# The band table of a mixing stage with its pole-channel index innermost: stationary operands read with a step of 16 elements

## Chip, core and metric

The kernel runs on one core of a Trainium2 chip. The metric is the device time of one execution in microseconds (us). The kernel before took 8625.83 us, the median of 2 runs (8625.47 and 8626.19).

## What is computed

The input x has 32 samples of 16 channels of 256x256 pixels. Two layers follow each other, each adding to its own input. Layer 0 normalises x in groups of channels, mixes four 3x3 convolution kernels per sample by a small attention over pooled values, and convolves. Layer 1 normalises again and applies a Laplace neural operator. What matters here is its first half:

```python
alpha = jnp.fft.fft2(x, axes=(-2, -1))
A = 1.0 / (omega1[:, None, None, None] - weights_pole1[None])
Bm = 1.0 / (omega2[:, None, None, None] - weights_pole2[None])
S = jnp.einsum('ikpq,oikp,xikq->oxik', weights_residue, A, Bm)
output_residue1 = jnp.einsum('biox,oxik->bkox', alpha, S)
...
x1 = jnp.fft.ifft2(output_residue1, s=(Ny, Nx), axes=(-2, -1)).real
```

For each of the 256x256 frequencies, S is a 16x16 matrix that mixes the channels of all 32 samples. It is never stored whole: the kernel builds it from the two pole tables while it mixes.

## The kernel before

The kernel has four phases, one after the other: statistics, waves (the convolution and the forward transform), mixing, and the inverse transform. The change lies in `mixing_phase` (L1025 to L1386).

**Data of the mixing phase.** The spectrum lies in device memory and is brought in by groups: 32 groups g, each of 8 wave rows by 16 channels on the 128 partitions, in two buffers `D`. Each group has four units u of 32 waves of the other axis (`NU`, `UB`), so there are 128 units U = 4g + u. `A16` holds the pole table of one axis as float16 in a high and a low part, `[P, 2, 16, 129]` with the wave innermost; `T16` holds the other table multiplied by the residues, also as a high and a low part.

**The band table.** `band(g)` (L1203 to L1220) writes `bd`, float16, with eight multiplications on VectorE, each of 1024 elements per partition (L1214): a high and a low part, two signs, cosine and sine. Each takes 16 channels k by 4 waves a from `A16`, spreads them over 16 positions i by the mask `same`, and leaves a block-diagonal 128x128 matrix for every k. For g = 0 two more of 256 elements follow (L1218). In memory `bd` before is `[part, sign, k, column]`, so the 128 columns of one matrix are next to each other (step of 1 element), and the innermost index of the multiplication is i.

**The units on TensorE.** `coefficients(g, u)` (L1338 to L1352) makes the mixing matrices of a unit: 4 banks f of `psG`, each of 8 channels by 3 products (high by high, high by low, low by high), 96 pairs of a weight load and a matmul in all. The stationary operand of each is one 128x128 matrix of `bd`, the moving one 64 columns of `T16`. Before the first unit of a group TensorE waits for `bd_ok`, that is for `band` of that group (L1341). The body of a unit (L1356 to L1384) first makes the coefficients of the next unit, then mixes its own: 32 waves by two float32 products, L1382 with columns of `D` as the moving operand (a step of 256 float32 elements) and L1383 with the turned copy `R` (next to each other). Each float32 product appears as two matmuls in the trace. TensorE has no other work in this phase, and its order is as written.

**The other engines.** ScalarE (L1273) and VectorE (L1125, in `empty`) copy `psG` to the mixing matrices `S` of the next unit, two buffers. GpSimd scales `D` into `raw` (L1319) and turns it into `R` (L1310, L1311), one unit ahead. VectorE scales the products in `psX` (L1249) and adds `raw` back into `D` (L1253). VectorE's order in a unit is: `empty` for the next unit; in the third unit of a group (u = 2) `band(g + 1)`; then L1249 four times and L1253 four times. SyncE brings in group g + 2 when group g is stored.

Of the kernel before, what the change touches and what calls it, by code (L numbers as in the profile page):

```python
# [17 lines left out]
B, C, H, W = 32, 16, 256, 256  # L18
# [4 lines left out]
P = 128  # L23
# [25 lines left out]
ALU = mybir.AluOpType  # L49
# [93 lines left out]
class Chain:  # L143
# [11 lines left out]
    def link(self, ins):  # L155
        self.n += 1
        ins.then_inc(self.sem, 1)
        self.eng.wait_ge(self.sem, self.base + self.n)
# [359 lines left out]
def for_samples(eng, body):  # L518

    with eng.Fori(0, B - 3, 2) as it:  # L520
        for s in range(2):
            body(it + s, s, False)
    for s in range(2):
        body(B - 2 + s, s, s == 1)
# [500 lines left out]
def mixing_phase(nc, io, keep):  # L1025
    with ExitStack() as ctx:
# [6 lines left out]
        sb16 = lambda name, shape: ctx.enter_context(nc.sbuf_tensor(name, shape, F16))  # L1033

        A16 = [sb16(f"A16_{r}", [P, 2, C, 129]) for r in range(2)]
        T16 = sb16("T16", [P, 2, C * P * 2])
        D = [t[:, 0:B * 256].rearrange("p (n l) -> p n l", n=B) for t in Dp]

        def columns(s, u, b0, n, streams=2):


            if streams == 2:
                return D[s].rearrange("p n (h c b) -> p h b c n", h=2, c=2)[:, u // 2, UB * (u % 2) + b0:UB * (u % 2) + b0 + n]
            start = 128 * (u // 2) + UB * (u % 2) + b0
            v = Dp[s][:, start:start + B * 256].rearrange("p (n l) -> p n l", n=B)[:, :, 0:192]
            return v.rearrange("p n (c o) -> p c n o", c=3)[:, :, :, 0]
        bd = sb16("bd", [P, 2, 2, C, P])
        const = sb("const2", [P, SMALL[1] - SMALL[0]])
        lam = keep["lam"]
        same_neg = sb("same_neg", [P, 16])  # L1050
        same = sb16("same", [P, 2, 16])
# [5 lines left out]
        psG = ctx.enter_context(nc.psum_tensor("psG2", [P, 4, 512], F32))  # L1057
# [35 lines left out]
        @block.sync  # L1093
        def _(sp):
            sp.dma_start(const[:], io["const"][:, SMALL[0]:SMALL[1]]).then_inc(const_in, 16)
            sp.wait_ge(stdp_ok, 1)
            src = io["coef"].rearrange("b (g r) i l -> g (r i) b l", r=KG)

            def load(g, s):
                sp.dma_start(D[s], src[bass.ds(g, 1)].rearrange("o p b l -> (o p) b l")).then_inc(d_in[s], 16)  # L1100

            load(0, 0)
            load(1, 1)

            def body(g, s, more):
                sp.wait_ge(m_emptied, 4 + 4 * NU * (g + 1))
                sp.dma_start(src[bass.ds(g, 1)].rearrange("o p b l -> (o p) b l"), D[s]).then_inc(d_stored, 16)
                sp.wait_ge(d_stored, 16 * (g + 1))
                if more:
                    load(g + 2, s)  # L1110

            with sp.Fori(0, NGRP - 3, 2) as it:
                for s in range(2):
                    body(it + s, s, True)
            for s in range(2):
                body(NGRP - 2 + s, s, False)
# [12 lines left out]
        def _(dve):  # L1129
# [18 lines left out]
            for r, parts in enumerate(((xs[0], xs[1]), (xs[2], xs[0]))):  # L1148
                for c, x in enumerate(parts):
                    out = lhs[r].rearrange("p (k c m i) -> p c k m i", k=C, c=2, m=M)[:, c]  # L1150
                    ins = dve.tensor_tensor(out, x.rearrange("p (k m o) -> p k m o", k=C, o=1).broadcast_to([P, C, M, 16]),
                                            on_channel.broadcast_to([P, C, M, 16]), ALU.mult)
# [29 lines left out]
            for r in range(2):  # L1182
                v = lambda x: x.rearrange("p (k b) -> p k b", k=C)
# [10 lines left out]
            v = lambda x: x.rearrange("p (k b q) -> p k b q", k=C, q=2)  # L1194
# [8 lines left out]
            def band(g):  # L1203

                first = isinstance(g, int) and g == 0
                for part in range(2):
                    v = bd[:, part].rearrange("p s k (a c i) -> p s c k a i", a=4, c=2)
                    for sign, tabs in enumerate(((0, 1), (1, 0))):
                        for cs, r in enumerate(tabs):
                            mk = same[:, 1 if sign == 1 and cs == 0 else 0].rearrange("p (a o i) -> p a o i", a=1, o=1)  # L1210
                            src = A16[r][:, part]
                            sv = src[:, :, bass.ds(g * 4, 4)].rearrange("p k (a o) -> p k a o", o=1)
                            out = v[:, sign, cs]
                            ins = dve.tensor_tensor(out, sv.broadcast_to([P, C, 4, 16]), mk.broadcast_to([P, C, 4, 16]), ALU.mult)  # L1214
                            if first and sign == 1 and cs == 1:

                                link(ins)
                                ins = dve.tensor_tensor(out[:, :, 0], src[:, :, 128:129].broadcast_to([P, C, 16]),  # L1218
                                                        same[:, 0:1].broadcast_to([P, C, 16]), ALU.mult)
                ins.then_inc(bd_ok, 1)  # L1220

            def empty(U, s):
                empty_straight(dve, dve.tensor_copy, U, s, 2, (2, 3), s_dve)
                empty_straight(dve, dve.tensor_copy, U, s, 3, (0, 1, 2, 3), s_dve)

            band(0)
            dve.sem_inc(s_dve, 2)
            dve.sem_inc(m_emptied, 4)
# [99 lines left out]
        @block.tensor  # L1328
        def _(pe):
            pe.wait_ge(rows_ok, 1)  # L1330
            for k in range(C):
                if k >= 4:
                    pe.wait_ge(t_ok, k - 3)
                pe.matmul(psG[:, k % 4, 0:129], lhs[0][:, P * k:P * (k + 1)], Be[:, 129 * k:129 * (k + 1)], start=True, stop=True)
                pe.matmul(psG[:, k % 4, 256:256 + P], lhs[1][:, P * k:P * (k + 1)], Bo[:, 129 * k:129 * k + P], start=True, stop=True).then_inc(t_filled, 1)
            pe.wait_ge(t_ok, C)

            def coefficients(g, u):  # L1338
                U = g * NU + u
                if u == 0:  # L1340
                    pe.wait_ge(bd_ok, g + 1)  # L1341
                for f in range(4):
                    if f < 3:
                        pe.wait_ge(s_act, 3 * U + f + 1)
                    if f > 1:
                        pe.wait_ge(s_dve, 2 * U + f - 1)
                    for k in range(8):
                        kk = 8 * (f % 2) + k
                        at = (kk * P + UB * u) * 2
                        for t, (b, x) in enumerate(((0, 0), (0, 1), (1, 0))):  # L1350
                            mm = pe.matmul(psG[:, f, 64 * k:64 * k + 64], bd[:, b, f // 2, kk], T16[:, x, at:at + 64], start=(t == 0), stop=(t == 2))  # L1351
                    mm.then_inc(s_filled, 1)  # L1352

            coefficients(0, 0)

            def body(g, s, last):  # L1356
                for u in range(NU):
                    U = g * NU + u
                    turns = R[u % 2][:].rearrange("p b c n -> p (b c n)")
                    if u < NU - 1:  # L1360
                        coefficients(g, u + 1)
                    elif not last:
                        coefficients(g + 1, 0)
                    pe.wait_ge(s_act, 3 * U + 6)
                    pe.wait_ge(s_dve, 2 * U + 4)
                    pe.wait_ge(turned, U + 1)
                    for f in range(4):
                        pe.wait_ge(m_emptied, 4 * U + f + 1)
                        for h in range(HEADS):
                            b = HEADS * f + h  # L1370
                            if u == 0 and b == 0:

                                own = columns(s, 0, 0, 1)[:, 0]
                                pe.matmul(psX[:, f, 0:B], S[0][:, 0, 0], own[:, 0], start=True, stop=True)
                                mm = pe.matmul(psX[:, f, B:2 * B], S[0][:, 0, 1], own[:, 1], start=True, stop=True)
                                continue

                            full = h < HEADS - 1
                            wide = 64 + (PAD if full else 0)
                            out = psX[:, f, 64 * h:64 * h + wide]  # L1380
                            straight = columns(s, u, b, 1, 3) if full else columns(s, u, b, 1)[:, 0]
                            pe.matmul(out, S[u % 2][:, b, 0], straight, start=True, stop=False)  # L1382
                            mm = pe.matmul(out, S[u % 2][:, b, 1], turns[:, 64 * b:64 * b + wide], start=False, stop=True)  # L1383
                        mm.then_inc(mixed, 1)  # L1384

            for_samples(pe, body)  # L1386
# [265 lines left out]
```

## Time and profile before

| | |
|---|---|
| Median of 2 runs | 8625.83 us (8625.47 to 8626.19) |
| Span of the profiled execution, first to last instruction | 8596.4 us |
| Median less this span | 29.4 us |
| TensorE busy | 83% of the span |
| VectorE busy | 67% |
| ScalarE, GpSimd busy | 34%, 26% |
| Mean granted TensorE clock | 0.938 |
| Mixing phase on TensorE | 4071.5 to 6894 us |

The page gives the span of the profiled execution and lists no device time for it beside the two runs above. In the views, PE is TensorE's matmuls, PEld its weight loads, DVE VectorE, ACT ScalarE, POOL GpSimd. A line of the timeline merges several instructions: its duration runs from the start of the first to the end of the last, so the pace of a stream is read from the start of one line to the start of the next. A matmul that follows others starts before the last of them has drained. The ends of matmuls are modelled. The granted clock 1.00 is 2.4 GHz and 0.50 is 1.2 GHz.

### The profile page before, as it was taken

The page shows a single profiled execution, that of the slowest core. Times are in us where ns is not written, and L with a number is a line of the kernel's source. Part 1 is how long each engine was busy: PE and PEld are TensorE (multiplying, and loading weights), DVE is VectorE, ACT ScalarE, POOL GpSimd, SP SyncE. Part 2 cuts the span into 40 slices and gives each one's busy share as a digit, 9 for nine tenths or more (in the row PEclk, how much of TensorE's full clock was granted, in tenths as well). Part 3 has the DMA queues.
Part 4 walks back from the last instruction along what each step waited for, and adds up shares of the span by engine and source line. Part 5 has one row for each costly group of instructions (what it writes and reads, how often), then busy time and mean ns, then how long its engine had stood idle before and what let it go on. Part 6 is the DMA issues. An engine that isn't in the chain of part 4 may idle for free. (4 is left out here: it accounts for less than half of the span.)

```text
span 8596.4 us, 187527 instructions
## 1 busy us (share of the span) xinstructions
PE 7104.9 (83%) x75728; PEld 6562.4 (76%) x75728; DVE 5739.2 (67%) x12511; ACT 2881.4 (34%) x4506; POOL 2250.0 (26%) x677
## 2 busy tenths in 40 slices
PE   0048888888888888870999999999999949999999
PEld 0037777777777777760999999999999948888888
DVE  8947777777777677779566666666666645555555
ACT  0034444444444444430222222222222223333333
POOL 4521112211222221100544444444444500000000
PEclk9989999999999999985999999999999969999999
DMA  8745544554444455520344444353444334444444
GB/s 346 295 63 106 101 94 94 98 99 94 94 96 97 94 106 104 98 61 21 85 93 99 99 94 104 82 111 84 105 94 97 81 111 166 178 167 167 178 166 148
DMA packets 659768, 1003.70 MB, mean 117 GB/s; under 512 B 61982, under 2 KB 637982, under 8 KB 638110
## 3 DMA queue, kind: packets, MB, share of 16 engines
q1 hardware_dynamic: 658974, 992.33, 45.6%
q8 instruction: 594, 9.73, 0.5%
q14 instruction: 200, 1.64, 0.1%
HBM read 587.38 MB, written 404.82 MB: 115 GB/s over the span
## 5 line engine op out<-in xcount | busy, mean ns | idle before, releaser
L1382 PE MATMUL psX<-D,S 128*128 128x96 f32 (+1 forms) x8128 | 2016.7, 337 | 2.3 <-DVE D L1253 2.0
L1383 PE MATMUL psX<-R,S 128*128 128x96 f32 (+1 forms) x8128 | 1533.9, 270 | 0.0
L1383 PEld LDWEIGHTS psX<-R,S 128*128 128x128 f32 x8128 | 1489.5, 207 | 0.0
L1273 ACT ACTIVATE S<-psG 32x512 f32<-32x512 f32 x1280 | 753.3, 589 | 2165.0 <-PE psG L1351 2148.4
L801 POOL TENSOR_TENSOR X<-raw_x,X 128x2048 f16<-128x2048 f32 x192 | 683.7, 3561 | 2585.4 <-ACT raw_x L920 2585.4
L842 PE MATMUL psV<-ws,X 128*128 128x96 f16 x24768 | 1127.6, 210 | 280.8 <-issue 165.4
L842 PEld LDWEIGHTS psV<-ws,X 128*128 128x128 f16 x24768 | 1113.5, 100 | 293.9 <-issue 174.8
L1382 PEld LDWEIGHTS psX<-D,S 128*128 128x128 f32 x8128 | 1256.8, 195 | 2.7 <-issue 2.7
L1319 POOL TENSOR_TENSOR raw<-D,stdp 128x2048 f32<-128x2048 f32 x128 | 724.3, 5658 | 1455.6 <-DVE D L1253 1455.6
L1249 DVE SCALAR_TENSOR_TENSOR psX<-psX,back_g,back_x 128x512 f32<-128x512 f32 x512 | 377.5, 757 | 935.3 <-PE psX L1383 792.8
L932 ACT ACTIVATE halves<-psV 128x480 f32<-128x480 f32 (+2 forms) x544 | 312.7, 575 | 1369.3 <-PE psV L842 907.9
L1351 PE MATMUL psG<-T,bd 128*128 128x64 f16 x12288 | 471.3, 207 | 313.1 <-DVE bd L1218 139.3
L1351 PEld LDWEIGHTS psG<-T,bd 128*128 128x128 f16 x12288 | 462.0, 108 | 321.3 <-issue 307.6
L857 PEld LDWEIGHTS psV<-const,U 128*128 128x128 f32 x4096 | 540.8, 214 | 185.8 <-DVE U L710 123.3
L857 PE MATMUL psV<-const,U 128*128 128x128 f32 x4096 | 558.1, 299 | 145.2 <-DVE U L710 118.8
L1577 PEld LDWEIGHTS psB<-inv,Zr 128*128 128x128 f32 x4096 | 618.1, 191 | 52.6
L879 PEld LDWEIGHTS psC<-tab_y,U 128*128 128x128 f32 x4096 | 483.3, 193 | 187.2 <-ACT U L956 180.6
L1577 PE MATMUL psB<-inv,Zr 128*128 128x128 f32 x4096 | 622.1, 274 | 0.0
L1575 PE MATMUL psB<-Tm,E 128*128 128x256 f32 x2048 | 611.7, 380 | 0.0
L1518 DVE SCALAR_TENSOR_TENSOR O<-psB,bt,hb 128x256 f32<-128x256 f32 x512 | 247.6, 484 | 513.9 <-ACT hb L1545 513.9
L717 DVE BATCH_NORM_STATS2 st<-U 128x6 f32<-128x60 f32 (+1 forms) x4608 | 577.1, 206 | 9.9
L710 DVE TENSOR_TENSOR U<-psV,halves 128x480 f32<-128x480 f32 (+1 forms) x576 | 507.6, 964 | 105.8 <-ACT halves L932 105.8
(265 smaller groups left out, 10468.8 us busy)
## 6 DMA issues: line engine op xcount, KB each, us to landing
raw_x<-in_x SPq DMA_DIRECT2D x1248, 128.0 KB, 5.7
x_in<-in_x SPq DMA_DIRECT2D x32, 4096.0 KB, 14.1
coef<-U SPq DMA_DIRECT2D x64, 2048.0 KB, 10.3
D<-coef SPq DMA_DIRECT2D x32, 4096.0 KB, 23.1
coef<-D SPq DMA_DIRECT2D x32, 4096.0 KB, 25.2
G<-coef SPq DMA_DIRECT2D x64, 2048.0 KB, 12.8
out<-O SPq DMA_DIRECT2D x128, 1024.0 KB, 4.5
raw_x<-in_x SPq DMA_DIRECT2D x160, 48.0 KB, 1.9
```

Of the source, the lines that this page charges most:

```text
L710: ins = dve.tensor_tensor(Y[:, h, :, RO * j0:RO * j0 + rows].rearrange("p o y -> p y o"), psV[:, slot, 0, 0:rows * C].rearrange("p (y o) - ...
L717: ins = dve.bn_stats(st[:, g, h, q], Y[:, h, 2 * g:2 * g + 2, RO * j0:RO * j0 + rows])
L801: pool.tensor_tensor(Xs[1][:, j0:j1, 1:W + 1], raw_x[:, c % 2, 0:j1 - j0], Xs[0][:, j0:j1, 1:W + 1], ALU.subtract).then_inc(normed, 1)
L842: mm = pe.matmul(out[:, (j - j0) * NO:(j - j0 + 1) * NO], Xs[xr][:, j, h * P + dx:h * P + dx + P], ws[wr][:, dx], start=(t + dx == 0), sto ...
L857: mm = pe.matmul(psV[:, (s + q) % 2, yh, a:a + P], Y[:, half, 2 * g + i, yh * P:(yh + 1) * P], dft_x[:, half], start=True, stop=True)
L1273: copy = lambda out, in_: act.activation(out, in_, ACT.Identity)
L1319: pool.tensor_tensor(raw[:], columns(s, u, 0, UB), stdp[:].rearrange("p (a o n) -> p a o n", a=1, o=1).broadcast_to([P, UB, 2, B]), ALU.mu ...
L1351: mm = pe.matmul(psG[:, f, 64 * k:64 * k + 64], bd[:, b, f // 2, kk], T16[:, x, at:at + 64], start=(t == 0), stop=(t == 2))
L1382: pe.matmul(out, S[u % 2][:, b, 0], straight, start=True, stop=False)
L1383: mm = pe.matmul(out, S[u % 2][:, b, 1], turns[:, 64 * b:64 * b + wide], start=False, stop=True)
L1575: pe.matmul(out, E1[:, i, P * h:P * h + P], Tm[:, i], start=True, stop=False)
L1577: mm = pe.matmul(out[:, P * t:P * t + P], Zr[:, i % 4, t, P * h:P * h + P], inv[:, 1, t], start=False, stop=(t == 1))
```

## The change

The band table's channel index moves from outside the 128 columns to inside them: `bd` becomes `[part, sign, column, k]`. The stationary operand of a coefficient matmul then has its 128 columns 16 float16 elements (32 bytes) apart. The multiplications that write the table run over a, i, k with k innermost, in place of k, a, i: they write 16 elements next to each other as before (and now rows of 16 that follow each other), but read `A16` with a step of 129 float16 elements (258 bytes) from one element to the next, where before one element was read 16 times. Sizes, counts of instructions, waits and semaphores are the same.

```diff
-        bd = sb16("bd", [P, 2, 2, C, P])
+        bd = sb16("bd", [P, 2, 2, P, C])
...
-                    v = bd[:, part].rearrange("p s k (a c i) -> p s c k a i", a=4, c=2)
+                    v = bd[:, part].rearrange("p s (a c i) k -> p s c a i k", a=4, c=2)
...
-                            mk = same[:, 1 if sign == 1 and cs == 0 else 0].rearrange("p (a o i) -> p a o i", a=1, o=1)
+                            mk = same[:, 1 if sign == 1 and cs == 0 else 0].rearrange("p (a i o) -> p a i o", a=1, o=1)
...
-                            sv = src[:, :, bass.ds(g * 4, 4)].rearrange("p k (a o) -> p k a o", o=1)
+                            sv = src[:, :, bass.ds(g * 4, 4)].rearrange("p k (a o) -> p a o k", o=1)
...
-                            ins = dve.tensor_tensor(out, sv.broadcast_to([P, C, 4, 16]), mk.broadcast_to([P, C, 4, 16]), ALU.mult)
+                            ins = dve.tensor_tensor(out, sv.broadcast_to([P, 4, 16, C]), mk.broadcast_to([P, 4, 16, C]), ALU.mult)
...
-                                ins = dve.tensor_tensor(out[:, :, 0], src[:, :, 128:129].broadcast_to([P, C, 16]),
-                                                        same[:, 0:1].broadcast_to([P, C, 16]), ALU.mult)
+                                ins = dve.tensor_tensor(out[:, 0], src[:, :, 128:129].rearrange("p k o -> p o k").broadcast_to([P, 16, C]),
+                                                        same[:, 0].rearrange("p (i o) -> p i o", o=1).broadcast_to([P, 16, C]), ALU.mult)
...
-                            mm = pe.matmul(psG[:, f, 64 * k:64 * k + 64], bd[:, b, f // 2, kk], T16[:, x, at:at + 64], start=(t == 0), stop=(t == 2))
+                            mm = pe.matmul(psG[:, f, 64 * k:64 * k + 64], bd[:, b, f // 2, :, kk], T16[:, x, at:at + 64], start=(t == 0), stop=(t == 2))
```

## Rows read from the trace of the kernel before

**Rows 1.** The page, part 1: busy time, share of the span, instructions.

```profile
PE 7104.9 (83%) x75728; PEld 6562.4 (76%) x75728; DVE 5739.2 (67%) x12511; ACT 2881.4 (34%) x4506; POOL 2250.0 (26%) x677
```

**Rows 2.** Busy time by engine in 980 us of the mixing phase.

```profile
core 0: us, PE busy (x) PEld busy (x) DVE busy (x) ACT busy (x) POOL busy (x), PEclk, DMA share, GB/s
5020.00:6000.00 980.00, 915.01 (x9970) 912.05 (x9970) 647.92 (x727) 260.18 (x443) 464.67 (x134) 0.94 0.43 96
```

**Rows 3.** Waits of TensorE, mixing phase: total us, times, longest.

```profile
PE psG L1351 <- DVE bd L1218: 139.3, 1, 139.3
PE psG L1351 <- DVE bd L1214: 119.7, 31, 3.9
...
PE psX L1374 <- POOL R L1311: 8.4, 1, 8.4
```

**Rows 4.** Timeline of TensorE's matmuls: start, us, line, shape, count, [idle before <-releaser].

```profile
5007.82 0.39 PE L1382 MATMUL psX<-D,S 128*128 128x64 f32 x2
5008.03 0.37 PE L1383 MATMUL psX<-R,S 128*128 128x64 f32 x2
5008.24 2.96 PE L1351 MATMUL psG<-T,bd 128*128 128x64 f16 x96
5011.03 0.56 PE L1382 MATMUL psX<-D,S 128*128 128x96 f32 x2
5011.41 0.37 PE L1383 MATMUL psX<-R,S 128*128 128x96 f32 x2
5011.62 0.50 PE L1382 MATMUL psX<-D,S 128*128 128x96 f32 x2
5011.95 0.37 PE L1383 MATMUL psX<-R,S 128*128 128x96 f32 x2
...
5031.88 5.18 PE L1351 MATMUL psG<-T,bd 128*128 128x64 f16 x96 [3.88 <-DVE bd L1214]
5036.90 0.56 PE L1382 MATMUL psX<-D,S 128*128 128x96 f32 x2
```

**Rows 5.** Busy time and granted clock in two stretches after a wait.

```profile
4090.00:4092.00 2.00, 2.00 (x11) 2.00 (x11) 0.00 (x0) 0.00 (x0) 2.00 (x1) 0.50 0.80 215
5032.00:5036.00 4.00, 4.00 (x78) 4.00 (x78) 4.00 (x6) 2.56 (x5) 0.00 (x0) 0.50 0.00 0
```

**Rows 6.** Timeline of TensorE in the first of these stretches.

```profile
4091.03 0.63 PE L1382 MATMUL psX<-D,S 128*128 128x96 f32 x2
4091.48 0.62 PE L1383 MATMUL psX<-R,S 128*128 128x96 f32 x2
4091.89 0.63 PE L1382 MATMUL psX<-D,S 128*128 128x96 f32 x2
```

**Rows 7.** Timeline of VectorE across the third unit of a group.

```profile
5009.23 3.73 DVE L1253 TENSOR_TENSOR D<-psX,raw 128x512 f32<-128x512 f32 x4
5012.99 4.22 DVE L1125 COPY S<-psG 32x512 f32<-32x512 f32 x6
5017.24 14.49 DVE L1214 TENSOR_TENSOR bd<-A,same 128x1024 f16<-128x1024 f16 x8
5031.76 2.73 DVE L1249 SCALAR_TENSOR_TENSOR psX<-psX,back_g,back_x 128x512 f32<-128x512 f32 x4
```

**Rows 8.** Timeline of GpSimd in the same stretch.

```profile
5018.63 3.44 POOL L1310 TENSOR_TENSOR R<-D,minus 128x1024 f32<-128x1024 f32 x1
```

**Rows 9.** Groups of VectorE before 4071 us: count, busy us, mean ns, idle before.

```profile
L710 DVE TENSOR_TENSOR U<-psV,halves 128x480 f32<-128x480 f32 x512 | 475.3, 1011 | 105.8 <-ACT halves L932 105.8
L690 DVE TENSOR_TENSOR U<-psV,halves 128x512 f32<-128x512 f32 x512 | 326.9, 684 | 251.1 <-ACT halves L932 251.1
L776 DVE TENSOR_REDUCE part<-prod 128x256 f32<-128x1024 f32 x128 | 247.9, 1937 | 4.4
L731 DVE TENSOR_REDUCE s<-part 128x16 f32<-128x288 f32 x32 | 14.5, 453 | 1.1
L1214 DVE TENSOR_TENSOR bd<-A,same 128x1024 f16<-128x1024 f16 x8 | 9.2, 1218 | 0.0
```

## The prediction

> **What bounds the kernel now.** I read the busy shares first: TensorE leads with 83% [rows 1]. The chain of waits on the page was no use here, since it ends inside the last phase. So I went to the mixing phase, the only place that reads the band table, and took its busy times by stretch: TensorE works 915 of 980 us, VectorE 648 [rows 2]. The list of waits says what the rest is: once per group, 31 times, TensorE stands about 3.9 us for the band table, 119.7 us in all [rows 3]. The timeline shows one such group [rows 4]. A unit is 96 coefficient pairs, then the mixing. The pairs go from 5008.24 to 5011.03, 2.79 us or 29.1 ns a pair. After the 3.88 us wait the clock is granted at 0.50, which is 1.2 GHz [rows 5], and the same 96 pairs take from 5031.88 to 5036.90, 5.02 us or 52.3 ns a pair. So the phase is set by TensorE's own stream plus one wait on VectorE per group, and the change touches both: every weight load of the 12288 pairs (128 units by 96), and every band multiplication.
>
> **Weight loads.** No row of before shows a stationary operand with a step; all are read element after element. What is there is a moving operand with a step. L1382 reads `D` with 1024 bytes between elements, L1383 reads `R` without gaps, both with the same stationary shape. From line to line, L1382 with 96 columns takes 0.33 us for its two matmuls, or 165 ns each, with 64 columns 0.21 us, 105 ns each; L1383 takes 0.21 us with either width [rows 4]. The stepped read thus costs (165 - 105)/32 = 1.9 ns a column by two-digit times; dividing whole, 165/96 and 105/64, gives 1.64 to 1.72. I use 1.67. At the 1.2 GHz clock L1382 takes 0.45 us and L1383 0.41 [rows 6]: the stepped read does not double with the clock, for 225 ns a matmul hardly exceeds the 205 of the gapless one. So I take 1.67 ns per stepped element as set by memory, not by the array.
>
> The bounds. Below: the load stays hidden behind its 64-column matmul and the pair stays at 29.1 ns; a faster pair is excluded, since neither the matmul nor the number of columns changes. Above: 128 columns one after the other at 1.67 ns, 213 ns. Between them: a float32 load of 128 columns needs at most the 102 ns pace of L1383 with 64 columns [rows 4], while a float16 load fits into 29.1, so float16 weights come in at least 3.5 times as wide. If that holds for stepped columns too, I count four streams (the next whole number) of 32 columns, each paying 1.67 ns a column: 53.4 ns. I take this value: it joins the two rows that are nearest, the present float16 pace and the stepped read. With 3.5 streams it would be 61.
>
> The Trainium skill ("TensorE: Matmul & The Clock Gate", Weight-path perf modes) describes such a fast weight load for 128 weights that are not FP32, reading 4 chunks of 32 columns "packed or strided", for column steps up to 1,024 elements. Taken to the letter it speaks for 29.1 ns; the stepped read of L1382 speaks for more.
>
> At 53.4 ns a unit's coefficients take 24.3 ns by 96 = 2.3 us longer at the full clock. In the unit behind the wait the pair already takes 52.3 ns, so there the load hides and costs about 0.1 us. Per group that is three units of 2.3 us on TensorE's stream, which nothing covers except the one wait.
>
> **Band multiplications.** On VectorE the innermost read changes from one element used 16 times to a step of 258 bytes. Undisturbed, an operation takes 1218 ns for 1024 elements [rows 9]; with 159 ns fixed (the duration of L731, 453 ns for 288 gapless elements, leaves about the same) that is 1.03 ns an element. L776 reads with a step of 512 bytes: 1937 ns for 1024, 1.74 an element. L710 writes with a step of 1024 bytes: 1011 ns for 480, 1.78, where L690 without a step needs 684 for 512, 1.03 [rows 9]. Ends: zero, if 2-byte reads are spared, and 0.77 us an operation from L710. A gain is excluded, because one operand stays a broadcast and the other now has a step. I take L776, a read like the new one: 0.71 ns by 1024 = 0.72 us, eight times, 5.8 us per band. Eight undisturbed operations would be 9.7 us, but they take 14.49 [rows 7]; the rest is time behind GpSimd's instructions, such as L1310 stretched to 3.44 us [rows 8]. That part stays, so the 5.8 us add in full.
>
> The band starts when the copies of `psG` end, 5017.24 [rows 7]. Those copies begin at 5012.99, behind L1253, and bank f = 3 is wanted 1.4 us later, at 5014.4 (two of six equal copies). With pairs at 53.4 ns the last bank is filled at 5008.24 + 5.13 = 5013.4, in time, so the band's start does not move. Its end moves by 5.8 us, TensorE's arrival by 2.3: the wait grows from 3.9 to 7.4 us. Behind the band stand VectorE's L1249 and L1253, as late as the band. TensorE needs the first emptied `psX` bank 2.73 us plus one fourth of 3.73 after the band's end [rows 7], 3.7 us, and is busy with coefficients for 5.0, so no further wait appears. GpSimd turns `R` for the next unit at the band's head [rows 8], and it is wanted only behind the next coefficients; it has room.
>
> **The sum.** Per group 3 by 2.3 + (5.8 - 2.3) = 10.4 us, for 31 groups 322 us. The last group has three more slow units and no band: 7 us. The first band and units grow too, some 10 us, but TensorE stands 8.4 us for `R` right after [rows 3], so 2 us remain. Together 331 us on a span of 8596.4 us. The span lies 29.4 us under the median of the runs; that difference is outside the phase and stays. 8625.8 + 331 = **8957 us**, 3.8% slower. Its own range is 8930 to 9080: with 0.77 us an operation 12 us more, with pairs of 61 ns 45, with 2.3 us more in the slow-clock unit 71, and some 25 less where part of the band's growth hides behind GpSimd.
>
> **Rivals.**
> - *Stepped loads are free, the band is slow.* The fast load takes 32-byte steps within 29.1 ns. For it: no row shows a stepped load that is slow. Against: the stepped moving read. TensorE then arrives as now and waits 5.8 us longer, 31 times: 180 us, **8806 us**. This is also the outcome of the fast-load rule of the Trainium skill named above, with the band as in the sum.
> - *Not slower: 2-byte elements pay nothing for a step.* All the rows that pay (L1382, L776, L710) hold 4-byte elements. If a step costs only those, both the load and the band keep their times. It decides from a pair at or under 29.1 ns and a band operation at 1.22 us: **8626 us**. Against it: nothing in the rows ties the cost to the bytes used. The Trainium skill ("Advanced Engine Details and Errata", SBUF Cachelines) speaks of 16-byte lines and a penalty for a different line at each access; 32 bytes and 258 bytes both leave the line, so by that rule this rival falls.
> - *Slow loads, band spared.* Per group 3 by 2.3 - 2.3 = 4.6 us, since the wait of 3.9 absorbs one unit: 143 + 7, **8776 us**.
> - *The wide load is lost.* The load then paces like the float32 one, 102 ns, 205 at the slow clock: 7.0 us more per unit at full clock and some 7 in the unit behind the wait. The band starts 3.7 us later because f = 3 fills later; the wait grows by 5.8 + 3.7 - 7.0 = 2.5. About 31 us a group, **9605 us**.
> - *Lost, and stepped too:* 213 ns a pair, 17.7 us a unit, 15.5 behind the wait, about 71 us a group: **10890 us**.
>
> A gain needs the wait and its slow clock gone: 31 by (3.9 + 2.2) = 189 us at most, and nothing in the change shortens the band.
>
> **How the numbers follow.** The forecast has 0.49, free loads with a slow band 0.14, nothing paid 0.08, slow loads with the band spared 0.08, the wide load lost 0.09, lost and stepped 0.10, some gain 0.02. The range leaves out nothing paid, the gain and the dearest case, 0.20 together: 8760 to 9630. Two per cent, 173 us, is about what a measurement can tell from no change: the bounds are 8453 and 8798. Under 8798 lie nothing paid, most of the case with the band spared (0.06) and a third of the first rival (0.05), so 0.19; faster 0.02, slower 0.79.
>
> **What would show it.** In the timeline, 96 coefficient pairs at full clock in 5.1 us (2.8: loads free; 9.8: wide load lost; 20: stepped as well), and about 5.0 still in the unit behind the wait. An undisturbed band multiplication at 1.9 us (1.2: spared). The wait for the band at about 7.4 us. L1382 and L1383 unchanged. The prediction is wrong if the parallel streams share one read path, if the band hides behind GpSimd more than now, or if the clock behaves differently during slower pairs.

## The result and the profile after

The changed kernel took 8994.13 us (median of 2 runs, 8990.2 and 8998.06) against 8625.83: 1.0436 times before, interval 1.0397 to 1.0476. It is slower by 4.4%, or 368 us between the medians; 331 us were predicted, to 8957 us.

The page's first part, with PE now at 7417.9 us where [rows 1] had 7104.9, 313 us more:

```profile
PE 7417.9 (82%) x75728; PEld 6874.6 (76%) x75728; DVE 5958.7 (66%) x12511; ACT 2879.6 (32%) x4506; POOL 2282.4 (25%) x677
```

VectorE has 220 us more too, and the counts of instructions are the same. The waits of TensorE in the mixing phase, as in [rows 3]:

```profile
PE psG L1351 <- DVE bd L1214: 204.9, 31, 7.0
PE psG L1351 <- DVE bd L1218: 144.5, 1, 144.5
...
PE psX L1374 <- POOL R L1311: 2.5, 1, 2.5
```

The wait for the band grew from 119.7 to 204.9 us in total. The wait for `R` at the phase's start shrank from 8.4 to 2.5 us: it took up the first band's growth, as the prediction had it. The timeline of TensorE across one group, to be held against [rows 4]:

```profile
5049.37 6.12 PE L1351 MATMUL psG<-T,bd 128*128 128x64 f16 x96
5055.33 0.56 PE L1382 MATMUL psX<-D,S 128*128 128x96 f32 x2
...
5071.93 0.36 PE L1383 MATMUL psX<-R,S 128*128 128x64 f32 x2
5079.19 6.19 PE L1351 MATMUL psG<-T,bd 128*128 128x64 f16 x96 [6.89 <-DVE bd L1214]
5085.20 0.66 PE L1382 MATMUL psX<-D,S 128*128 128x96 f32 x2
```

The 96 pairs take 5.96 us (5049.37 to 5055.33), 62 ns a pair, where they took 2.79. Behind the wait they take 6.01 us, nearly the same, though the clock there is half (the column before the last two is the granted clock):

```profile
5050.00:5054.00 4.00, 4.00 (x68) 4.00 (x67) 3.97 (x5) 2.90 (x5) 0.00 (x0) 1.00 0.81 219
5080.00:5084.00 4.00, 4.00 (x69) 4.00 (x67) 4.00 (x6) 3.01 (x6) 0.00 (x0) 0.50 0.00 0
```

As many pairs a microsecond at 1.2 GHz as at 2.4: the load of a stepped operand is not set by the array's clock. The timeline of VectorE, beside [rows 7], and a line of GpSimd's, beside [rows 8]:

```profile
5050.36 4.19 DVE L1253 TENSOR_TENSOR D<-psX,raw 128x512 f32<-128x512 f32 x4
5054.59 4.22 DVE L1125 COPY S<-psG 32x512 f32<-32x512 f32 x6
5058.84 20.20 DVE L1214 TENSOR_TENSOR bd<-A,same 128x1024 f16<-128x1024 f16 x8
...
5060.13 4.10 POOL L1310 TENSOR_TENSOR R<-D,minus 128x1024 f32<-128x1024 f32 x1
```

The band takes 20.20 us, 5.7 more than the 14.49 of before, and starts right behind the copies as it did. Counted from the start of the coefficient pairs of that unit, however, it starts 0.47 us later than before: 9.47 us (5049.37 to 5058.84) where it was 9.00 (5008.24 to 5017.24, [rows 4] and [rows 7]). The delay lies ahead of the copies, where the four additions of L1253 take 4.19 us in place of 3.73. The eight operations of the first band, which runs before GpSimd turns anything, show what one costs by itself: 1858 ns, where [rows 9] have 1218.

```profile
L1214 DVE TENSOR_TENSOR bd<-A,same 128x1024 f16<-128x1024 f16 x8 | 14.4, 1858 | 0.0
```

Eight times 0.64 us make 5.1 of the 5.7; the other 0.6 is more time beside GpSimd, whose L1310 is stretched in turn, to 4.10 us from 3.44. Put together, a group costs 3 x (5.96 - 2.79) + (6.01 - 5.02) + (6.89 - 3.88) = 13.5 us more. In 14 of the groups it is about 2 us less, and the place is the first unit after the loop has turned. There TensorE idles ahead of the coefficients and again behind their first bank, and the profile names nothing that it waited for (`issue`); this is read here as a wait for its next instructions. The lines are of before (first two) and after (last two):

```profile
4259.51 0.87 PE L1351 MATMUL psG<-T,bd 128*128 128x64 f16 x24 [1.37 <-issue]
4262.67 3.48 PE L1351 MATMUL psG<-T,bd 128*128 128x64 f16 x72 [2.29 <-issue]
```

```profile
4301.88 1.68 PE L1351 MATMUL psG<-T,bd 128*128 128x64 f16 x24 [1.81 <-issue]
4305.03 4.67 PE L1351 MATMUL psG<-T,bd 128*128 128x64 f16 x72 [1.48 <-issue]
```

The 31 groups that wait for a band, 17 by 13.5 and 14 by 11.5, make 390 us by these rows of single groups; the ratio says 376 on 8625.8, its interval 342 to 411.

### The profile page after: what moved, and what is told of

Its sections match the earlier page's. It is cut to its first block and busy times, and to the rows that moved or that the text cites. A ratio compares the mean times of both kernels' runs of the same rounds, so it can differ in the third digit from the quotient of the medians.

```text
span 8996.2 us, 187527 instructions
## 1 busy us (share of the span) xinstructions
PE 7417.9 (82%) x75728; PEld 6874.6 (76%) x75728; DVE 5958.7 (66%) x12511; ACT 2879.6 (32%) x4506; POOL 2282.4 (25%) x677
## 5 line engine op out<-in xcount | busy, mean ns | idle before, releaser
L1382 PE MATMUL psX<-D,S 128*128 128x96 f32 (+1 forms) x8128 | 2014.9, 337 | 2.0 <-DVE D L1253 2.0
L1382 PEld LDWEIGHTS psX<-D,S 128*128 128x128 f32 x8128 | 1257.0, 195 | 2.4 <-issue 2.4
L1351 PE MATMUL psG<-T,bd 128*128 128x64 f16 x12288 | 786.6, 233 | 392.1 <-DVE bd L1214 204.9
L1249 DVE SCALAR_TENSOR_TENSOR psX<-psX,back_g,back_x 128x512 f32<-128x512 f32 x512 | 379.2, 757 | 1092.2 <-PE psX L1383 960.8
L1351 PEld LDWEIGHTS psG<-T,bd 128*128 128x128 f16 x12288 | 779.7, 166 | 399.8 <-issue 393.3
L1214 DVE TENSOR_TENSOR bd<-A,same 128x1024 f16<-128x1024 f16 x256 | 631.9, 2536 | 1.0
## 6 DMA issues: line engine op xcount, KB each, us to landing
coef<-U SPq DMA_DIRECT2D x64, 2048.0 KB, 10.4
```

The costliest lines, as they stand in the source:

```text
L1214: ins = dve.tensor_tensor(out, sv.broadcast_to([P, 4, 16, C]), mk.broadcast_to([P, 4, 16, C]), ALU.mult)
```

## The experiments

The theory: the loss is two separate costs, the stepped weight load (62 ns a pair, apart from the clock) and the stepped read of the band multiplication (5.7 us a group, on TensorE's wait). The rivals: that one of them is only a shadow of the other, or of the order of writing. Each kernel is compared with runs of the kernel before on the same chip: 8604.57 us for each part alone and for the steps of 1 to 15; 8606.27 for the turned pole table, the steps of 20 to 64, the narrow products and the band in halves; 8601.69 for the band that steps both ways, the steps of 33 to 63 and the last variant. Where a diff shows an expression without its line, only that operand of the line changed.

**Each part alone.** In the first, the band is written as before and only the load steps:

```diff
-  bd[:, b, f // 2, kk]
+  bd[:, b, f // 2].rearrange("p k n -> p (k n)").rearrange("p (n k) -> p n k", k=C)[:, :, kk]
```

> The band table is written as in the kernel before; the stationary operand of a coefficient matmul is read with a step of 16 elements across it, so it mixes the columns of all channels (the matrices are not those of the reference). Theory (the step of the load costs 62 ns a pair, set by memory, apart from the band): 96 pairs take 5.9 us at full clock and 6.0 behind the wait, a band operation stays at 1.21 us undisturbed and the band at 14.5 us, the wait for the band falls from 3.9 to about 0.8 us, and the time is about 8625 + 31 x (3 x 3.15 + 0.95 - 3.15) + 9 = 8860 us. Rival (the pairs are slow because the table was written by other writes, or because of what VectorE does beside): 96 pairs stay near 2.8 us and the time near 8626.

It took 8790.42 us, 1.0223 times before (1.0206 to 1.0240). The wait for the band (31 times in all, longest 1.1 us):

```profile
PE psG L1351 <- DVE bd L1214: 33.4, 31, 1.1
```

The pairs are as slow as in the changed kernel (median start to start 62 ns), with a band that is written as before: the load's own step does it. The time is 50 us below the 8840 that the expectation gives, taken from the 8605 of before on this chip; 28 of them are the loop-turn units above, which it left out, and the rest stays open. The wait fell to 1.1 us a group, not to 0.8, since here too the band starts later: L1253 ahead of it is slowed as in the changed kernel.

```profile
5071.91 4.19 DVE L1253 TENSOR_TENSOR D<-psX,raw 128x512 f32<-128x512 f32 x4
```

In the second, the band is written and read as in the change, and the load is gapless again:

```diff
-  bd[:, b, f // 2, :, kk]
+  bd[:, b, f // 2].rearrange("p n k -> p (n k)")[:, P * kk:P * kk + P]
```

> The band table is written as in the changed kernel; the stationary operand is read as 128 neighbouring elements (the matrices are not those of the reference). Theory (the band's stepped read costs 0.7 us an operation and lands on TensorE's wait): undisturbed band operation 1.83 to 1.96 us, band 20.2 us, pairs at 29 ns, wait about 9.7 us, time about 8625 + 31 x 5.7 = 8802 us. Rival (the band's growth hides behind GpSimd or elsewhere when the pairs are fast): the wait stays under 6 us and the time within 60 us of 8626.

It took 8767.14 us, 1.0191 times before (1.0174 to 1.0208). One unit behind the wait and one at full clock:

```profile
5010.75 5.30 PE L1351 MATMUL psG<-T,bd 128*128 128x64 f16 x96 [9.57 <-DVE bd L1214]
5057.85 2.96 PE L1351 MATMUL psG<-T,bd 128*128 128x64 f16 x96
...
5058.85 3.72 DVE L1253 TENSOR_TENSOR D<-psX,raw 128x512 f32<-128x512 f32 x4
```

The pairs are back at 29 ns and the wait stands at 9.6 us, 5.7 more than before. L1253 is back at 3.72 us, so it is the stepped load beside it that slows VectorE's additions; by what means was not tried. The two parts, 186 and 163 us, make 349 of the 368: separate costs, and they add because the wait for the band stays above zero in both.

**What in the band costs.** The changed kernel, with the pole table stored channel innermost, so that the multiplication reads neighbours again:

```diff
-  A16 = [sb16(f"A16_{r}", [P, 2, C, 129]) ...]
+  A16 = [sb16(f"A16_{r}", [P, 2, 129, C]) ...]
...
-  sv = src[:, :, bass.ds(g * 4, 4)].rearrange("p k (a o) -> p a o k", o=1)
+  sv = src[:, bass.ds(g * 4, 4)].rearrange("p (a o) k -> p a o k", o=1)
```

> The changed kernel with the pole table A16 stored as [part, wave, channel], so that the band multiplication reads neighbouring elements again and still writes rows of 16; loads keep their step of 16. Theory (the band's growth is its stepped read): undisturbed band operation back to about 1.21 us, band 14.5 us, wait for the band about 1.1 us as in e1_load_step_alone, time near that run's, 1.022 times before. Rival (the growth comes from the order of writing, or from the mask's operand standing still): operation stays at 1.9 us and the time at 1.043 times before.

It took 8822.76 us, 1.0244 times before (1.0229 to 1.0260), about that of the load step alone. The instructions on `bd` of the changed kernel, and then of this one (minimum, median and maximum ns):

```profile
L1214 DVE TENSOR_TENSOR bd<-A,same x256: 1828/1956/4269, 4075.3 to 7171.7; 128x1024 f16<-128x1024 f16 x128
```

```profile
L1214 DVE TENSOR_TENSOR bd<-A,same x256: 1208/1214/3473, 4090.9 to 7014.8; 128x1024 f16<-128x1024 f16 x128
```

The written order and the mask are the same in both; only the read changed, and the operation is back at 1214 ns. The band's growth is its stepped read. A last one writes the table of before with the channel innermost, so that both the read and the write step (mask and read are those of the change):

```diff
-  v = bd[:, part].rearrange("p s k (a c i) -> p s c k a i", a=4, c=2)
+  v = bd[:, part].rearrange("p s k (a c i) -> p s c a i k", a=4, c=2)
```

> The band table of the kernel before (columns next to each other), written by multiplications with the channel innermost, so that they read with a step of 258 bytes and write with a step of 256. Loads without a step. If the two steps overlap in the pipeline: 1.9 us an operation, as with the read alone, and about 8770 us. If they add up: 2.6 us or more, the band 25 us or more, and 8930 us or more.

It took 9435.09 us. Overlapping steps, 1.9 us an operation, are out; the other expectation, 2.6 us or more, holds only as a lower bound, far under what came:

```profile
L1214 DVE TENSOR_TENSOR bd<-A,same x256: 4771/4962/6802, 4066.5 to 7624.9; 128x1024 f16<-128x1024 f16 x128
```

At 4771 ns for 1024 elements this is about 4.5 ns an element (less the 159 ns of the prediction), against 1.6 for the stepped read with rows of 16 written in place, and 1.78 for the stepped float32 write of L710 in [rows 9]. Whether the 2-byte write alone does it, or only together with the stepped read, was not separated.

**Which step costs.** The kernel before, with another step in each of the four banks, so that one execution shows four loads beside each other. The diff for the first; the others differ in the numbers:

```diff
-  bd[:, b, f // 2, kk]
+  bd[:, b, f // 2].rearrange("p k n -> p (k n)")[:, kk:kk + 127 * (2, 4, 8, 15)[f] + 1:(2, 4, 8, 15)[f]]
```

> The kernel before, with the stationary operand of the four banks f read with steps of 2, 4, 8 and 15 elements of 2 bytes (other columns than the reference's). Line theory (a step costs once each element lies in another stretch of 16 bytes): step 2 and 4 near 29 ns a pair, 8 and 15 near 62 ns. Packing theory (the fast load needs neighbouring 2-byte elements): already step 2 costs all of the 62 ns. Bank theory (a power of two is special): 15 clearly under 62 ns.

> The same with steps of 1, 6, 12 and 3 elements, starting at element kk (for odd kk not on 4 bytes). Step 1 near 29 ns a pair in every theory, unless the odd start costs. Line theory: step 3 (6 bytes) near 29 ns, 6 (12 bytes) between 29 and 62, 12 (24 bytes) near 62. Packing theory: 3, 6 and 12 all near 62 ns.

Each line below is a stretch of one bank of 24 pairs, of L1351 alone: its length over 24 is the pace (the counts include pairs that reach across the border). The two runs took 8695.62 and 8667.36 us. Steps 2, 4, 8, 15:

```profile
5021.97:5022.67 0.70, 0.67 (x23) 0.70 (x24) 1.00 0.39 60
5022.67:5023.47 0.80, 0.80 (x31) 0.80 (x28) 1.00 0.29 55
5023.47:5024.91 1.44, 1.44 (x30) 1.44 (x28) 1.00 0.05 12
5024.91:5026.38 1.47, 1.47 (x28) 1.47 (x26) 1.00 0.09 29
```

Steps 1, 6, 12, 3:

```profile
5016.92:5017.62 0.70, 0.68 (x24) 0.70 (x25) 1.00 0.00 0
5017.62:5018.75 1.13, 1.13 (x31) 1.13 (x28) 1.00 0.00 0
5018.75:5020.19 1.44, 1.44 (x28) 1.44 (x27) 1.00 0.76 158
5020.19:5020.89 0.70, 0.70 (x28) 0.70 (x26) 1.00 1.04 197
```

Steps of 1, 2 and 3 elements (2 to 6 bytes): 29 ns a pair. 4 (8 bytes): 33. 6 (12 bytes): 47. 8 (16 bytes): 60. 12 and 15: 60 and 61, and 16 of the changed kernel 62. The cost rises until each element lies in 16 bytes of its own and then stands still: the line theory. The packing theory would have 2 and 3 slow, the bank theory 15 fast; both fall. The Trainium skill ("Advanced Engine Details and Errata", SBUF Cachelines) speaks of 16-byte lines on which at least two hits are wanted; this trace agrees in the main, with 60 ns at one element a line and 33 at two, against 29 without a step. Two more looked past 16, reading `T16` with steps of 20, 32, 48, 64 and of 33, 56, 60, 63:

> The kernel before with the stationary operand read from T16 with steps of 20, 32, 48 and 64 elements in the four banks (not the band table, so other matrices). Line theory: 60 to 62 ns a pair at every one of them, as at 8 to 16. Rival (the cost goes on growing with the step, or powers of two meet in one bank): 32 and 64 over 70 ns.

> As e7_steps_20_32_48_64 with steps of 33, 56, 60 and 63 elements. If 64 elements (128 bytes, 90 ns in e7) is special as a power of two: 56, 60 and 63 near 65 ns. If the cost grows from some width on: 56, 60, 63 between 65 and 90, rising. The stretch of slow clock that began within the coefficient pairs in e7 should be shorter or absent if these pairs are shorter.

The banks of 20, 32, 48 and 64:

```profile
5287.13:5288.56 1.43, 1.43 (x25) 1.43 (x25) 1.00 0.28 78
5288.56:5290.06 1.50, 1.50 (x28) 1.50 (x27) 1.00 0.67 184
5290.06:5291.62 1.56, 1.56 (x28) 1.56 (x27) 1.00 0.75 181
5291.62:5293.76 2.14, 2.14 (x27) 2.14 (x25) 1.00 0.68 118
```

60, 62, 65 and 89 ns. The second run gives 59, 60, 63 and 59 ns for 33, 56, 60 and 63, here the bank of 63:

```profile
5059.41:5060.83 1.42, 1.42 (x27) 1.42 (x26) 1.00 0.65 132
```

The cost is nearly flat, 59 to 65 ns, but for 64 elements (128 bytes), which is special. Why was not tried. The first of the two took 9535.05 us, the second 8803.55, though the pairs of a unit differ by 0.84 us (6.63 and 5.79), 108 us over 128 units; the last section shows why.

**The load uncovered.** The kernel before with 16 moving columns in two of three products, steps 1, 2, 3, 4:

> The kernel before with 16 moving columns in the second and third product of each channel (64 in the first; the rest of those columns is left out), steps of 1, 2, 3 and 4 elements in the four banks. It shows the load where the matmul no longer hides it. Theory (lines of 16 bytes at 0.48 ns each, with a floor of the load itself): steps 1 and 2 at a common floor under 29 ns, 3 near 24 ns or the floor, 4 near 31. Rival (the load by itself always takes about 29 ns): all four at 29 ns or more.

```profile
5064.01:5064.66 0.65, 0.64 (x24) 0.65 (x25) 1.00 0.00 0
5064.66:5065.30 0.64, 0.64 (x30) 0.64 (x28) 1.00 0.00 0
5065.30:5065.95 0.65, 0.65 (x30) 0.65 (x28) 1.00 0.00 0
5065.95:5066.74 0.79, 0.79 (x30) 0.79 (x27) 1.00 0.09 21
```

27 ns for steps 1 to 3, 33 for 4, each the mean over pairs of which every third still has 64 columns. With a quarter of the columns in the other two the pair is hardly faster than 29 ns. So something other than the columns holds it near 27, the gapless load or a fixed cost of a pair; which of them was not separated. A step of 4 costs 33 ns with either width, so there the load sets the pace, and next to nothing covers what a step adds beyond that. The run as a whole took 8687.08 us, 81 more than the kernel before on its chip, although its pairs are shorter. Its granted clock is lower, 0.921 in the mean, where the eleven runs of before beside it have 0.937 to 0.942. In the stretch below, behind 1.33 and 2.27 us of idle time in a loop turn, it stays at 0.50 through a whole mixing, with TensorE busy throughout:

```profile
5014.00:5041.00 27.00, 27.00 (x130) 27.00 (x129) 5.65 (x8) 1.92 (x4) 7.39 (x3) 0.50 0.80 169
```

**A faster kernel.** TensorE's wait for the band was there before the change. The first variant writes the band of the kernel before sign by sign, with a semaphore count for each half, and puts L1249 between the operations:

```diff
+  for sign ...: for part ...: ... if part == 1 and cs == 1: ins.then_inc(bd_ok, 1)
...
-  if u == 0: pe.wait_ge(bd_ok, g + 1)
+  if u == 0 and f % 2 == 0: pe.wait_ge(bd_ok, 2 * g + f // 2 + 1)
```

> The kernel before with the band written sign by sign, each half reported on its own, so that TensorE can start banks 0 and 1 behind the first half; in that unit the L1249 multiplications stand between the band's operations, one behind the first, one behind the second and so on. Loads without a step. Theory (the wait for the band and the slow clock behind it are on TensorE's path, and psX must be emptied before mixing goes on): mixing of the fourth unit starts about 3.3 us earlier, 31 times: about 100 us less, 0.988 times before. Rival (the wait only moves to psX, since VectorE's work per group is the same): within 30 us of before.

8558.63 us, 0.9929 times before (0.9905 to 0.9952), about half of what was expected: the wait moved into the coefficients, 2.6 us between banks 1 and 2. VectorE and GpSimd still stood in each other's way: the first band operation takes 2.52 us beside GpSimd, against 1.21 alone. The second variant lets GpSimd turn `R` for the fourth unit only behind the band:

```diff
+  if u == NU - 2 and not last: pool.wait_ge(bd_ok, 2 * g + 4)
   turn(g, u + 1, s)
```

> As v1_band_in_halves, and GpSimd turns R for the fourth unit only when the band is written; VectorE does the first L1249, then the eight band operations in one go, then the other three L1249, and waits for raw only ahead of L1253. Theory (in v1 the band is late because its operations and GpSimd's turn lock each other out): the band takes about 10.5 us in place of 14.5, TensorE does not wait for it, mixing of the fourth unit waits for R at most 2 us; some 1.5 us a group less than v1, about 0.987 times before. Rival (the turn is now the late one and TensorE waits as long for R): same time as v1, 0.993.

8514.62 us, 0.9897 times before (0.9879 to 0.9915), 87 us less, where 0.987 was expected. Its timelines of VectorE, GpSimd and TensorE:

```profile
5075.66 9.68 DVE L1214 TENSOR_TENSOR bd<-A,same 128x1024 f16<-128x1024 f16 x8
...
5085.52 2.47 POOL L1318 TENSOR_TENSOR R<-D,minus 128x1024 f32<-128x1024 f32 x1 [9.21 <-DVE bd L1214]
...
5085.46 2.96 PE L1361 MATMUL psG<-T,bd 128*128 128x64 f16 x96
5090.03 0.57 PE L1392 MATMUL psX<-D,S 128*128 128x96 f32 x2 [1.61 <-POOL R L1319]
```

The same eight operations take 9.68 us in place of 14.49, and TensorE starts the coefficients without a wait and at full clock. What is late next is `R`, by 1.6 us. This kernel is faster than both, than the one before by 1%.

## The prediction step by step: what held and what was mis-sized

- **The path.** TensorE's stream and one wait per group set the phase; both grew, and no other wait took their place. As predicted.
- **The stepped load.** What held: the load stays far under the 102 ns of the float32 one, and its time does not change with the clock, 62 ns at either level. The size was off: 53.4 ns were taken, 62 measured, so the term was 2.3 us a unit and is 3.2, or 2.5 us a group too little in three units. The 1.67 ns a column came from a moving operand; the load shows 62/32 = 1.94 ns for a column of each of four streams. Those four streams were not shown: 102 and 29.1 ns are paces of pairs and bound each load only from above, so "at least 3.5 times as wide" did not follow from them. What the runs do show is a cost by 16-byte lines, 47 ns at 12 bytes and 60 at 16.
- **The unit behind the wait.** Predicted to cost 0.1 us because 53.4 ns hides behind 52.3; it costs 1.0, since 62 does not. The same error again. The range's 45 us for pairs of 61 ns left this unit out too: (61 - 52.3) by 96 by 31 is 26 us more.
- **The band.** 0.72 us an operation and 5.8 a group were predicted; 5.7 came, and in full, not hidden behind GpSimd. That the sum fits so well is luck: the row of another stepped read, L776, gave 0.72 us for an operation that grew by 0.64, and the time beside GpSimd, said to stay as it was, grew by 0.6 a group.
- **The wait.** 7.4 us predicted, 6.9 measured: 3.88 + 5.71 - 3.17 + 0.47. TensorE came later by 3.2, not 2.3, and the band started 0.47 later, where the prediction had that its start does not move. It looked for a delay in the filling of the last bank, and there was none; the delay came from L1253, slowed beside the stepped loads.
- **Missing from the sum.** TensorE's idle time in the first unit of each loop turn. It hid about 2 us of the slower pairs in 14 groups, some 28 us in all. This and the loads err in opposite ways: 10.4 us a group predicted, 13.5 in plain groups and 11.5 in the others measured. So the forecast came within 37 us of the median in part by luck.
- **The frame.** The 29.4 us between span and median were taken as lying around the span. They do not: the profiled execution of the changed kernel has a span of 8996.2 us and a time of 8998.06, 1.9 apart. So the profiled execution of before must have been a shorter one than the two timed. The difference cancelled, since it was added to both sides.
- **The rivals.** Free stepped loads, for which the Trainium skill's fast-load rule ("TensorE: Matmul & The Clock Gate", Weight-path perf modes) was named, fall at a step of 16; the trace agrees with "packed or strided" only up to 3 elements, 29 ns. 2-byte elements do pay, and the band was not spared. The wide load was not lost: 62 ns is under the 102 of the float32 load even with one element a line. In the price of that rival, "some 7" us behind the wait is less than its own 205 ns give, (205 - 52.3) by 96 = 14.7, unless the clock rises within the unit, which it did not say.

## What to carry to other kernels

A pair whose stationary operand has its columns 16 bytes or more apart takes twice as long here (59 to 65 ns against 29, and 89 at 128 bytes), and a matmul of 64 columns cannot cover that; up to 6 bytes the step was free. Such loads also slow VectorE's work beside them, the four additions of L1253 by 0.46 us. Look for a stepped read in any row of the trace, on any engine, before choosing a layout: L776 priced VectorE's step at 0.72 us for 0.64, and L1382 priced TensorE's within 15%. And before making an operation on the wait faster, see whom it is locked against: the same band took 14.5 us against GpSimd and 9.7 alone.

## What the runs showed that was not expected

**The clock can fall without a wait.** In the run with steps of 20 to 64 the 96 pairs last 6.6 us. About the end of such a unit the granted clock falls to 0.50, with TensorE busy all the time before, and it stays low through the mixing that follows:

```profile
5038.65 6.78 PE L1351 MATMUL psG<-T 128*128 128x64 f16 x96
```

```profile
5036.00:5044.00 8.00, 8.00 (x105) 8.00 (x104) 5.08 (x6) 3.65 (x7) 0.16 (x1) 1.00 0.83 165
5044.00:5046.00 2.00, 2.00 (x20) 2.00 (x20) 1.71 (x3) 1.95 (x4) 2.00 (x1) 0.84 0.93 276
5046.00:5060.00 14.00, 14.00 (x67) 14.00 (x67) 3.74 (x6) 0.34 (x1) 7.96 (x3) 0.50 0.64 168
```

Over the mixing phase the mean granted clock is 0.71 in this run (4068 to 7783 us) and 0.96 in the one with steps of 33 to 63 (4076 to 7055). At 0.50 a wave of the mixing takes 0.85 us in place of 0.54. By an estimate from these numbers the first run spends some 1900 us more at 0.50 and loses some 700 us by it, most of the 731 between the two. In the changed kernel (5.96 us) and in the run with steps of 33 to 63 (5.8 us) the clock stays at 1.00 through the pairs of a plain unit. The run where it falls has longer units and the 89 ns pairs of the 64-element step at once, so which of the two goes with the fall was not separated.

**A stepped 2-byte write is the dearest step.** With a stepped read beside it, 4771 ns against 1828 for the read alone and 1208 for neither, for the same 1024 elements (the shortest of each run).
